# Four-layer image block on one core: attention exponentials in PSUM, one k and v projection, channel-major output

### Which function is being tuned?

```python
# x: (8, 64, 64, 256) float32; _gn is a group norm over 32 groups
x = x + conv(_gn(x))          # layer 0: deformable convolution, 72 bilinear samples per token
x = x + nearest_code(_gn(x))  # layer 1: 1024 codes
x = x + linear_attn(_gn(x))   # layer 2, 8 heads of 32:
#   q, k, v = split(x @ w_qkv); q = softmax(q, over d) * 32**-0.5; k = softmax(k, over tokens)
#   context = k v^T per head; out = context^T q; out @ w_out
x = x + gated(_gn(x))         # layer 3:
#   x0, x1, x2 = x @ w1 + b1, x @ w2 + b2, x @ w3 + b3        (one number per token)
#   sm = softmax(x0[:, :, None] * x1[:, None, :], axis=1)      (4096 x 4096 per image)
#   gate = sigmoid(einsum("bn,bnm->bm", x2, sm)); return gate * x
```

### What does the change do?

In layer 3 the exponentials are written to the two banks of `psP` in pieces of 512 keys instead of an SBUF buffer in pieces of 1024. The sums of four 128-token tiles are finished together: one reciprocal, one sigmoid, four diagonals of the gate, one matmul that broadcasts it along the partitions, then a multiply and an add on 512 tokens in channel-major form. The output is stored channel-major, once per 512 tokens. x1 is computed by a broadcast matmul and picked out with the identity. In layer 2, k and v come from one projection 512 columns wide, the context is summed in PSUM over all tiles of an image, and the column of ones for k's sum is part of `vv`. The context is then transposed before the output weights are folded in.

```diff
# TensorE
+                mm(psM[:, 0:CH * (P + 1)], kmrow[0:1, C:C + P], cst[0:1, 0:CH * (P + 1)], True, False)
...
-                over_h(psP[:, 1, 0:C], lambda h: gt[:, h, :], lambda h: w_qkv[:, h, C:2 * C], more=True)
-                mm(psP[:, 1, 0:C], ones_m[0:1, :], kmrow[0:1, :], False, True)
-                over_h(psP[:, 1, C:2 * C], lambda h: gt[:, h, :], lambda h: w_qkv[:, h, 2 * C:3 * C])
+                over_h(psP[:, 1, :], lambda h: gt[:, h, :], lambda h: w_qkv[:, h, C:3 * C], more=True)
+                mm(psP[:, 1, :], ones_m[0:1, :], kmrow[0:1, :], False, True)
...
-                pe.wait_ge(S["q_acc"], m + 1)
                 for h in range(CH):
-                    a, k = h * (P + 1), slice(h * P, (h + 1) * P)
-                    mm(psM[:, a:a + P], vv[:, k], ke[:, k])
-                    ins = mm(psM[:, a + P:a + P + 1], ke[:, k], ones_m[:, 0:1])
+                    ins = mm(psM[:, h * (P + 1):(h + 1) * (P + 1)], ke[:, h * P:(h + 1) * P], vv[:, h, :], False, False)
...
-                for a in range(2):
-                    over_h(psP[:, a, :], lambda h: w13[:, a, h, :], lambda h: gn[:, h, :])
-                for q in range(QT):
-                    ins = over_h(psM[:, q:q + 1], lambda h: gn[:, h, q * P:(q + 1) * P], lambda h: w3[:, 1, h:h + 1])
+                for a, dst in enumerate((psP[:, 0, :], psO[:, :], psP[:, 1, :])):
+                    ins = over_h(dst, lambda h: w3[:, a, h:h + 1].broadcast_to([P, P]), lambda h: gn[:, h, :])
...
             def att_a(pi, s, q, par, i):
-                m = (pi * CHUNKS + s) * QT + q
-                pe.wait_ge(S["a_gt"], m + 1)
-                pe.wait_ge(S["a_out"], m + 1)
-                for h in range(CH):
-                    k = slice(h * P, (h + 1) * P)
-                    pe.transpose(psP[:, 0, k], gt[:, h, :], ident)
-                    ins = pe.transpose(psP[:, 1, k], xp[:, par, h, q * P:(q + 1) * P], ident)
-                ins.then_inc(S["a_tr"], 1)
                 if q == QT - 1:
-                    pe.wait_ge(S["a_tr"], m + 1)
-                    pe.sem_inc(S["xp_rel"], 1)
+                    c = pi * CHUNKS + s
+                    pe.wait_ge(S["a_dg"], c + 1)
+                    pe.wait_ge(S["a_out"], c + 1)
+                    mm(psM[:, :], ones_m, dg4.rearrange("p q n -> p (q n)")).then_inc(S["a_bc"], 1)
# ScalarE
-                affine(lambda h: gt[:, h, :], lambda h: xp[:, par, h, q * P:(q + 1) * P], "P")\
-                    .then_inc(S["a_gt"], 1)
+                    act.wait_ge(S["a_out"], pi * CHUNKS + s + 1)
+                    affine(lambda h: gn[:, h, :], lambda h: xp[:, par, h, :], "P").then_inc(S["a_gn"], 1)
                 act.wait_ge(S["x_own"], (pi + 1) * X_STEPS)
-                for j in range(4):
-                    act.wait_ge(S["a_ttr"], m * 4 + j + 1)
+                for j in range(CHUNKS):
+                    act.wait_ge(S["a_ttr"], m * CHUNKS + j + 1)
                     hold(act)
-                    act.activation(ex[:, j % 2, :], x02[:, 0, j * 1024:(j + 1) * 1024], ACT.Exp,
+                    act.activation(psP[:, j % 2, :], x02[:, 0, j * CHUNK:(j + 1) * CHUNK], ACT.Exp,
                                    bias=nb[:, 2, at(s * QT + q, 1)], scale=x1c[:, at(s * QT + q, 1)],
-                                   accum_out=dn[:, 0, j:j + 1]).then_inc(S["a_x"], 1)
+                                   accum_out=dn[:, q, 0, j:j + 1]).then_inc(S["a_x"], 1)
+                if q == QT - 1:
+                    act.wait_ge(S["a_feat"], pi * CHUNKS + s + 1)
+                    act.activation(gex[:, :], feat[:, :], ACT.Exp, scale=-1.0).then_inc(S["a_gex"], 1)
# VectorE
-                dve.wait_ge(S["q_ctx"], m + 2)
-                dve.tensor_tensor(ctxa[:, :, :], psM[:, 0:CH * (P + 1)].rearrange("p (h n) -> p h n", h=CH),
-                                  ctxa[:, :, :], ALU.add).then_inc(S["q_acc"], 1)
...
+                dve.scalar_tensor_tensor(dg4, psO[:, :].rearrange("p (q n) -> p q n", q=QT), b3[:, 1:2],
+                                         ident.unsqueeze(1).broadcast_to([P, QT, P]), ALU.add, ALU.mult)\
+                    .then_inc(S["l_own"], 1)
...
-                for j in range(4):
-                    dve.wait_ge(S["a_x"], m * 4 + j + 1)
-                    dve.tensor_tensor_reduce(ex[:, j % 2, :], ex[:, j % 2, :], x02[:, 1, j * 1024:(j + 1) * 1024],
-                                             1.0, 0.0, ALU.mult, ALU.add, dn[:, 1, j:j + 1]).then_inc(S["a_ttr"], 1)
+                for j in range(CHUNKS):
+                    dve.wait_ge(S["a_x"], m * CHUNKS + j + 1)
+                    dve.tensor_tensor_reduce(psP[:, j % 2, :], psP[:, j % 2, :], x02[:, 1, j * CHUNK:(j + 1) * CHUNK],
+                                             1.0, 0.0, ALU.mult, ALU.add, dn[:, q, 1, j:j + 1]).then_inc(S["a_ttr"], 1)
+                if q < QT - 1:
+                    return
...
-                dve.scalar_tensor_tensor(outt, psP[:, 0, 0:C], gate[:, :], xs, ALU.mult, ALU.add)\
-                    .then_inc(S["a_out"], 1)
+                dve.tensor_tensor(dg4, ident.unsqueeze(1).broadcast_to([P, QT, P]),
+                                  gate[:, :].unsqueeze(2).broadcast_to([P, QT, P]), ALU.mult).then_inc(S["a_dg"], 1)
+
+            def att_b(pi, s, q, par, i):
+                if q < QT - 1:
+                    return
+                c = pi * CHUNKS + s
+                dve.wait_ge(S["a_bc"], c + 1)
+                dve.wait_ge(S["a_gn"], c + 1)
+                dve.tensor_tensor(gn, gn, psM[:, :].unsqueeze(1).broadcast_to([P, CH, CHUNK]), ALU.mult)\
+                    .then_inc(S["a_gg"], 1)
+                dve.wait_ge(S["a_gg"], c + 1)
+                dve.tensor_tensor(xp[:, par, :, :], gn, xp[:, par, :, :], ALU.add).then_inc(S["a_out"], 1)
# SyncE, the store
-                sp.dma_start(out[at(pi, 1), at(s * CHUNK + q * P), :].rearrange("b p c -> p (b c)"), outt)\
-                    .then_inc(S["outst"], 16)
+                sp.dma_start(halves(out, pi, s * CHUNK, CHUNK), xp[:, par, :, :]).then_inc(S["outst"], 16)
```

More of the change, by code:

```diff
@@ L143, in build @@
         w_o0 = sb("w_o0", [P, CH, C])
-        wx = sb("wx", [P, 2048])
+        wx = sb("wx", [P, CH * 3 * C])
         w_qkv = wx[:, 0:CH * 3 * C].rearrange("p (h n) -> p h n", h=CH)
-        ex = wx[:, :].rearrange("p (s n) -> p s n", s=2)
         w_o2 = sb("w_o2", [P, CH, C])
@@ L150, in build @@
         w3 = cols[:, 4:7, :]
-        w13 = sb("w13", [P, 2, CH, P])
         b3 = sb("b3", [P, 3])
@@ L154, in build @@
         om_bc = sb("om_bc", [P, NPROJ])
-        kmrow = sb("kmrow", [1, C])
         pad = sb("pad", [P, CH, PROWS, PITCH])
@@ L171, in build @@
         lg = wy.rearrange("p a m -> p (a m)")[:, 0:2 * QT * G].rearrange("p (i g) -> p i g", i=2)
-        wout = sb("wout", [P, QT, NW])
+        wout = wx[:, 0:QT * NW].rearrange("p (q n) -> p q n", q=QT)
         ls6 = sb("ls6", [P, QT, 6])
@@ L191, in build @@
         gt = R3[:, 0:C].rearrange("p (h n) -> p h n", h=CH)
-        ke, vv = R3[:, C:2 * C], R3[:, 2 * C:3 * C]
+        ke = R3[:, C:2 * C]
+        vv = sb("vv", [P, CH, P + 1])
         qe, qn = R3[:, 3 * C:4 * C], R3[:, 4 * C:5 * C]
-        xs, outt = R3[:, C:2 * C], R3[:, 2 * C:3 * C]
         big = sb("big", [P, 8192])
@@ L211, in build @@
         rden = sb("rden", [P, CH])
-        dn, dn2 = sb("dn", [P, 2, 4]), sb("dn2", [P, 2])
-        rec, feat, gex, gate = (sb(k, [P, 1]) for k in ("rec", "feat", "gex", "gate"))
-        gate1 = sb("gate1", [P, 1])
+        dn, dn2 = sb("dn", [P, QT, 2, CHUNKS]), sb("dn2", [P, QT, 2])
+        rec, feat, gex, gate, gate1 = (sb(k, [P, QT]) for k in ("rec", "feat", "gex", "gate", "gate1"))
         xmm = sb("xmm", [P, 2])
@@ L218, in build @@
         km = sb("km", [P, CH, CHUNKS])
-        ctxa = sb("ctxa", [P, CH, P + 1])
         cm = gt
+        cmT = R3[:, C:2 * C].rearrange("p (h n) -> p h n", h=CH)
         M = sb("M", [P, CH, C])
+        kmrow = M[0:1, :, :].rearrange("p h n -> p (h n)")
+        dg4 = M[:, :, :].rearrange("p h n -> p (h n)").rearrange("p (q n) -> p q n", q=QT)
         xmn = sb("xmn", [P, 2, CHUNKS])
@@ L251, in build @@
             "vector": {"f_stat": 1, "tab_evac": 2, "c_own": 4, "samp_ready": 2, "x1_ready": 1, "big_free": 1, "row_upd": 1, "row_idx": 1, "vq_sc": 2,
-                       "vq_diag": 2, "km_red": 1, "q_sub": 1, "q_acc": 1, "o_upd": 1, "l_red": 1, "a_ttr": 2,
-                       "a_out": 1, "xp_rel": 2, "tab_free": 2, "x1_free": 1, "off_stored": 1, "out_free": 1},
+                       "vq_diag": 2, "km_red": 1, "q_sub": 1, "q_n": 1, "o_upd": 1, "l_red": 1, "a_ttr": 2,
+                       "a_out": 1, "xp_rel": 2, "tab_free": 2, "x1_free": 1, "off_stored": 1},
             "scalar": {"f_applied": 1, "q_ev": 1, "q_T": 1, "l_ev": 1},
@@ L264, in build @@
             km_gn km_mm km_red km_own km_row km_rowc
-            q_gt q_mm q_own q_sub q_ev q_exp q_n q_ctx q_acc q_tr q_T
```

(123 more changed lines are left out.)

### What does the profiler show before the change?

One profiled execution on the slowest core, in us unless ns is written; L12 is line 12 of the kernel. 1 busy time (PEld: TensorE's weight loads), 2 busy tenths in 40 slices (PEclk: granted clock), 3 DMA queues, 4 the chain that ended last, 5 costly groups with the idle time before them and its releaser, 6 DMA issues.

```text
span 24620.5 us, 134478 instructions
## 1 busy us (share of the span) xinstructions
PE 8167.7 (33%) x29640; PEld 5684.0 (23%) x29640; DVE 13057.5 (53%) x14494; ACT 3646.7 (15%) x7029; POOL 17750.1 (72%) x18468
## 2 busy tenths in 40 slices
PE   3002142531434224342334414353143422433144
PEld 2001121321323122231223212132132312312023
DVE  5434554457534675347644486445753467534544
ACT  1000000113001220013101130011300122000214
POOL 4777777777777777777777777777777777777720
PEclk6555566665766557665666656666576655655566
DMA  2222222232222222232222322223222222222211
GB/s 83 66 73 80 65 79 78 82 92 81 76 80 87 85 81 78 77 93 78 79 81 77 96 72 82 79 81 94 79 76 80 87 85 79 70 65 79 67 55 38
DMA packets 1066501, 1916.65 MB, mean 78 GB/s; under 512 B 329201, under 2 KB 568049, under 8 KB 1066098
## 3 DMA queue, kind: packets, MB, share of 16 engines
q0 software_dynamic: 591360, 1213.34, 18.3%
q1 hardware_dynamic: 474738, 699.17, 8.5%
HBM read 1587.18 MB, written 324.01 MB: 78 GB/s over the span
## 4 chain that ended last, share of the span: by engine, by line
POOL 72%; issue 24%; PE 2%; DVE 1%; ACT 1%; DMA 0%; POOLq 0%; SPq 0%; ACTq 0%; DVEq 0%
POOL gath L660 72%; PE psP L886 1%; PE psF L886 1%; PE psM L886 0%; ACT wx L806 0%; DMA big<-in_embT,r 0%; ACT R L711 0%; PE psO L886 0%; DVE r L1200 0%; DVE big L1192 0%; DVE m L1197 0%; DVE wx L1327 0%; DVE samp L1529 0%; PE psM L952 0%; POOLq L657 0%
## 5 line engine op out<-in xcount | busy, mean ns | idle before, releaser
L660 POOL DMA_INDIRECT gath<-table,win x18432 | 17719.7, 961 | 5834.3 <-issue 5834.3
L1522 DVE TENSOR_TENSOR gath<-gath,psW 128x4608 f32<-128x4608 f32 x512 | 2532.7, 4947 | 6655.5 <-DMA gath<-table,win 6655.5
L1529 DVE TENSOR_REDUCE samp<-gath 128x128 f32<-128x4608 f32 x512 | 4066.0, 7941 | 3.2
L874 ACT ACTIVATE sT<-psS 128x256 f32<-128x256 f32 x256 | 98.3, 384 | 10160.9 <-PE psS L1102 10160.9
L806 ACT ACTIVATE wx<-big,nb,x1c 128x1024 f32<-128x1024 f32 x1024 | 1259.6, 1231 | 2047.3 <-DVE dn L1327 2020.8
L1327 DVE CUSTOM_DVE_ANT_0 wx<-wx,big 128x1024 f32<-128x1024 f32 x1024 | 1244.4, 1224 | 431.3 <-ACT wx L806 382.5
L886 PE MATMUL psF<-w_in,stg 128*128 128x256 f32 x4352 | 1293.5, 465 | 268.3 <-ACT stg L838 246.6
L1102 PE MATMUL psS<-cst,samp 128*128 128x128 f32 x512 | 145.5, 378 | 3468.5 <-DVE samp L1529 3468.2
L886 PE MATMUL psP<-wx,R 128*128 128x256 f32 x3072 | 1197.1, 547 | 152.4 <-ACT R L711 139.2
L886 PEld LDWEIGHTS psF<-w_in,stg 128*128 128x128 f32 x4352 | 1025.5, 240 | 527.6 <-issue 298.8
L886 PE MATMUL psM<-big 128*128 128x128 f32 x7168 | 1025.1, 311 | 147.5 <-DVE big L1219 147.5
(11 more groups left out here) (186 smaller groups left out, 13354.0 us busy)
## 6 DMA issues: line engine op xcount, KB each, us to landing
gath<-table,win POOLq DMA_INDIRECT x18432
xp<-x SPq DMA_DIRECT2D x384, 512.0 KB, 4.2
table<-R SPq DMA_DIRECT2D x238, 512.0 KB
x<-xp SPq DMA_DIRECT2D x128, 512.0 KB, 2.9
R<-in_xT SPq DMA_DIRECT2D x112, 512.0 KB, 5.1
sampling<-wout SPq DMA_DIRECT2D x64, 720.0 KB, 3.6
win<-sampling SPq DMA_DIRECT2D x256, 180.0 KB, 2.4
xr<-in_xT SPq DMA_DIRECT2D x256, 128.0 KB, 2.3
```

Source lines behind the costliest of these rows:

```text
L660: pool.indirect_dma_start(gath[:, slot, k, :], None, table[:, :], bass.IndirectOffsetOnAxis(ap=win[:, slot, k:k + 1].bitcast(U32), axis=0))\
L1522: dve.tensor_tensor(quads, quads, wps[:, 4 * j * HK:4 * (j + 1) * HK].unsqueeze(2) .broadcast_to([P, HK * 4, GC]), ALU.mult).then_inc(S["c ...
L1529: return dve.tensor_reduce(samp[:, j * P:(j + 1) * P].rearrange("p (g c) -> p g c", g=G // 2), gath[:, slot, j * HK:(j + 1) * HK, :].rearr ...
```

### How long did it take before?

| what | value |
|---|---|
| median of 3 runs | 24613.7 us (24611.29 to 24625.52) |
| profiled execution | 24622.36 us, span 24620.5 us |
| GpSimd busy | 17750.1 us, 72% |
| VectorE busy | 13057.5 us, 53% |
| TensorE busy | 8167.7 us, 33% |
| ScalarE busy | 3646.7 us, 15% |
| gathers (line 660) | 18432, 961 ns each, 5834.3 us between them under "issue" |
| exponentials (line 806) | 1024, 1231 ns each |
| multiply and sum of the exponentials (line 1327) | 1024, 1224 ns each |

### What was predicted before the run?

The prediction took GpSimd's gathers, following each other without a wait, to set the end while images are sampled, with the last image's work exposed. Sum: 24613.7 - 148 (gathers) + 20 (last image) = 24486 us, range 24425 to 24570.

### Did it help?

The edit hardly moved the run time (-0.14%).

The kernel after takes 24574.78 us (median of 20 runs, 24569.84 to 24592.95) against 24612.0 us for the kernel before, run beside it (median of 20): 37 us less, a ratio of 0.9986 with a 95% interval of 0.9979 to 0.9992. Faster, but by 0.14%, less than the 0.2% that counts as a clear gain here.

A forecast was written before the change was run, and what follows sets the result against it.

The forecast's parts named there:

- Gathers are held up by VectorE's multiply of two SBUF tiles: While images are sampled: a gather meeting VectorE's two-SBUF multiply-reduce takes 1.28 us; one operand in PSUM ends the contention.
- 165 us to be had, less 17 us for new operations with two SBUF inputs: Gathers beside attention: 2.95 us per tile, 165 us over seven images; remaining two-SBUF work leaves some 148 us gained.
- 1.9 us against 19.5 us of multiplies: Attention beside gathers: two-SBUF work stays only in final add and gate's diagonal, about 1.9 us for 19.5 us before.
- VectorE keeps up, losing 2 to 3 us of its 7 us per tile: Sampling: VectorE waits 7 us per tile for gathered data; half-size pieces and joined finish cost it 2 to 3 us net.
- The last image's attention +18 us, and +2 us for a larger last store: Last image, exposed: four tiles and joined finish take 34.5 us instead of 32.2, +18 us in 8 chunks; last store +2.
- 2.72 - 1.07 = 1.65 us for two pieces: Last image's attention: halved streaming saves 1.07 of 2.72 us from exponential to exponential; eight pieces take 4 x 1.65 = 6.6 us.
- The finish, estimated at 8 us: Last image's attention: joined finish of four tiles takes about 8 us, within the 34.5 us for those tiles.
- The k and v projection even within 20 us: k and v projection with the context sums: taken as even, within 20 us either way.

### Why the prediction missed: the right mechanism, and a last image that cost 89 us and not 20

The prediction was 24486 us (24425 to 24570), clearly faster; measured are 24574.78 us, 0.14% faster and 5 us above the range. The main cause of the outcome: an exponential in PSUM leaves VectorE's multiply with one SBUF input, and that frees GpSimd's gathers (127 us net), while shorter pieces and wider matmuls lengthen the exposed work behind the last gather, nearly all of it the last image's (89 us).

- *Gathers are held up by VectorE's multiply of two SBUF tiles: right, and shown.* Over the last eight sampled tiles, 576 gathers, 58 take longer than 0.985 us before, 21.1 us over 0.945 us each in all, and all 58 start while that multiply runs. After, none that meets a multiply is lengthened. With only the exponentials of the kernel before moved to PSUM (in pieces of 512) no gather there is lengthened, and the last gather ended 161.6 us earlier; with those of the kernel after moved back to SBUF it ended 207 us later. By the Trainium skill (SBUF — State Buffer, Who interferes with whom) a VectorE instruction with at most one SBUF input does not contend with GpSimd; the traces agree.
- *165 us to be had, less 17 us for new operations with two SBUF inputs: the first held, the second was too small by half or more.* The gathers gained 127 us. In the kernel before, the gathers that started during a multiply were lengthened by 185.2 us in all. With nothing but the exponentials moved to PSUM, that is gone, some 24 us come back on other instructions with two SBUF inputs, and the last gather ends 161.6 us earlier. It ends 34.6 us later than that in the kernel after, the net price of the other parts: there the final add and the gate's diagonals, each once per 512 tokens, lengthen gathers by 49.7 and 3.5 us. The prediction priced the two by their own length, 1.9 us against 19.5 us of multiplies. But a gather pays for the part of the operation that is still to come when it starts. Over the last eight tiles before, 116 gathers started during a multiply: the 58 that did so in its first 0.88 us were lengthened, and the 58 that started in its last 0.12 us were not. The final add, in six of the seven images whose attention runs beside gathers, always begins at most 0.2 us before a gather, and that gather takes 1.85 to 1.99 us.
- *VectorE keeps up, losing 2 to 3 us of its 7 us per tile: the conclusion held, by little.* Its wait for gathered data fell from 53.5 to 7.5 us in 700 us, 6 us per tile. The gathers of a tile came 2 us sooner (743 us instead of 760 us for eight tiles), so the new pieces and finish cost it some 4 us per tile, and 1 us was left. GpSimd never waited for it.
- *The last image's attention +18 us, and +2 us for a larger last store: the step that failed most, +45 us together.* It took the cost of an exchange between ScalarE and VectorE as fixed and subtracted 1.07 us for half of the streaming, 2.72 - 1.07 = 1.65 us for two pieces. No run shows 1.07 us: two pieces take 1.83 us, 0.89 us less than two of 1024. The exponential fell only from 1.23 to 0.77 us, the multiply from 1.22 to 0.70 us, and reading VectorE's accumulator grew from 0.08 to 0.14 us. Over 128 pairs that is 128 x 0.18 = 23 us of the 25 us missed. Two other errors nearly cancel, by luck. The finish, estimated at 8 us, takes 8.1 us from its first reduction but sets the chain back by 8.8 us, so that 512 tokens take 38.4 us, not 34.5 us; and before, they took 32.2 and 33.8 us by turns, where 32.2 us was taken throughout. By the runs, the halved piece costs 49 us (with exponentials in SBUF the stage takes 301 us in pieces of 512 and 252 us in pieces of 1024), PSUM as such 7 us, and the joined finish gives back 11 us.
- *The k and v projection even within 20 us: +22.5 us.* A tile takes 6.58 us instead of 6.16 us at full clock, 13 us over 32 tiles; that the bias row now runs over 512 columns, though half of it is zero, is the likely reason, but it was not run by itself. More time at 1.2 GHz makes the rest: the granted clock of the stage is 0.63 of full speed against 0.67 before, and 15 of 24 intervals between tiles take 8.5 us or more against 12. This part varies by some 10 us from run to run with identical code. With k and v apart again the kernel took 24544.84 us, 30 us less.
- *Not in the sum at all: x0, x1, x2, +12.8 us, and the rest of image 6 after the last gather, +9.1 us.* The first has a third matmul group of 512 columns and, per 512 tokens, 0.74 + 0.69 us on VectorE to pick x1 out where an add of 0.21 us stood; neither was run by itself. The second takes 75.7 us before and 84.8 us after. It takes 80.9 us with the exponentials alone moved to PSUM in pieces of 512, and 78.8 us in the kernel after with pieces of 1024 in SBUF, so the shorter pieces are not all of it.

Sum of the errors: gathers 148 - 127 = 21 us, the work behind them 89 - 20 = 69 us, together 90 us, and 24486 + 90 = 24576 us.

### What carries over to other kernels?

When GpSimd issues gathers without a pause, a VectorE instruction with two SBUF inputs during which a gather starts is paid in the kernel's time. Move one operand to PSUM, and price the instructions that are left by when gathers start in them, not by their share of VectorE's time: here one final add per 512 tokens cost 49.7 us in all, the 16 multiplies per 512 tokens of the kernel before 185.2 us. The same edit is paid in full wherever its work is not hidden: price each stage of the exposed last image before the hidden ones. A change with several parts can be worth more with fewer of them: here the exponentials in PSUM, with the kernel before left as it was otherwise, gave 106 us, and the rest of the change took 69 us of that back.

### What did the runs show of the hardware?

- A gather that starts while VectorE runs an operation with two SBUF inputs ends 0.82 us after that operation, and never in less than 0.94 us. In the kernel before this fits 882 of the 884 gathers that started during a multiply within 0.01 us. A gather that was already under way when the operation began took its 0.94 us: over the last eight tiles before, none of 29 was lengthened. The kernel after shows both, first with the final add, then with the gate's diagonals:

```profile
17159.69 1.23 DVE L1357 TENSOR_TENSOR xp<-R,xp 128x1024 f32<-128x1024 f32 x1
17159.75 1.98 POOL L660 DMA_INDIRECT gath<-table,win  x1 [0.31 <-issue]
...
17143.68 0.94 POOL L660 DMA_INDIRECT gath<-table,win  x1 [0.30 <-issue]
17143.83 0.69 DVE L1345 TENSOR_TENSOR M<-cst,gate 128x512 f32<-128x512 f32 x1
```

- It is not only the multiply-reduce: plain adds and multiplies lengthen gathers as well. Over the last eight tiles of the kernel after, the final add (two SBUF inputs, 1.22 us) lengthened 6 of the 7 gathers that started during it and the gate's diagonals 7 of 7, while the 4.95 us product of gathered rows, whose second input is in PSUM, and the 7.9 us sum slowed none there. The Trainium skill (SBUF — State Buffer, Who interferes with whom) reports that a probe saw `tensor_tensor` not stall DMAs, and infers that descriptor generation needs only the write interface; its rule there is that two SBUF inputs contend with a GpSimd instruction that reads SBUF. These gathers went by the rule and not by that probe: the gather instruction itself took up to 1.99 us instead of 0.94 us.
- ScalarE's exponential with a sum took 0.77 us for 512 columns written to PSUM, 0.80 us to SBUF, and 1.23 us for 1024 to SBUF; VectorE's reading of its accumulator took 0.14 us after a multiply in PSUM and 0.08 us after one in SBUF.
